# Preparation of a graph layer kernel: keys one tile ahead, stores of normed rows left out

## What was changed

- Keys: the product with Wk alternates between banks 3 and 7, and each engine's order is turned so that the product, the relu and the exponential of tile t+1 come before the key sums of tile t. Normed rows rotate through three tiles instead of two.
- The normed rows are no longer stored in `xn_d`. Layer 1 loads rows of x instead, and ScalarE norms them in place (`row_normed`), with one more activation per window.
- SyncE issues no stores of normed rows. Its stash stores are no longer tied to the tiles: the groups of scaled rows are put behind 100, 110, 120, 130, 138, 138, 143 and 143 stash stores.
- The rows of part one are scaled two per tile from tile 34 on. Seven tiles of rows move from ScalarE to VectorE. Two stash gathers on GpSimd move ahead of two casts, and the degree work of VectorE runs one tile further ahead.

The diff, cut to its core:

```diff
 EARLY_STASH = 6
-LEAD_STASH, STASH_PER_TILE = 8, 2
+BEFORE_ROWS = (100, 110, 120, 130, 138, 138, 143, 143)
 DEG = USES
...
 CUTS = (0, 4 * XG, 6 * XG, W)
-H_DVE = CUTS[2]
+H_DVE = CUTS[2] - XG
+SCALE_FROM = 34
 RSQRT_BITS = 0x5F3759DF
...
-        xn_d = nc.dram_tensor("xn_d", [(W + 1) * P, D], F32).ap()
         h1_d = nc.dram_tensor("h1_d", [(W + 2) * P, D], F32).ap()
...
         bank = [ctx.enter_context(nc.psum_tensor(f"bank{i}", [P, 512], F32)) for i in range(8)]
+
+        xn_at, key_bank = (*t_b, u8), (3, 7)
...
             sp.wait_ge(s["consts"], N_CONSTS)
-            for table, b in ((xn_d, W), (h1_d, 0), (h1_d, W + 1), (h2_d, W + 1), (self1_d, W + 1), (self2_d, W + 1), (x1_d, W),
+            for table, b in ((h1_d, 0), (h1_d, W + 1), (h2_d, W + 1), (self1_d, W + 1), (self2_d, W + 1), (x1_d, W),
                              (r_d, 0)):
...
-
-            def xn_tile(t):
-                sp.wait_ge(s["xn_done"], t + 1)
-                sp.dma_start(rows(xn_d, t), t_b[t % 2][:, :]).then_inc(s[f"xn_out{t % 2}"], 16)
...
             sp.dma_start(slo_d[P:NSTASH, :], slo_rows[0:NSTASH - P, 1, :]).then_inc(s["blank_out"], 16)
-            group = 0
-            for t in range(W):
-                xn_tile(t)
-                if t == 4:
-                    sp.wait_ge(s["blank_out"], 16 * 10)
-                    low_ids(0)
-                while stored < min(NSTASH, LEAD_STASH + STASH_PER_TILE * t):
-                    stash_rows(stored)
-                    stored += 1
-                if t == CUTS[2] or t == CUTS[2] + 1:
-                    sp.wait_ge(s["h_act"], (group + 1) * XG)
-                    h1_rows(group * XG, XG)
-                    group += 1
-            for g in range(group, H_DVE // XG):
-                sp.wait_ge(s["h_act"], (g + 1) * XG)
-                h1_rows(g * XG, XG)
-                for _ in range(5):
-                    stash_rows(stored)
-                    stored += 1
-            for t, n in ((H_DVE, 4), (H_DVE + 4, XG - 4)):
-                sp.wait_ge(s["h_dve"], t + n - H_DVE)
+            groups = [(g * XG, XG, "h_act", (g + 1) * XG) for g in range(H_DVE // XG)]
+            groups += [(H_DVE, XG, "h_dve", XG), (CUTS[2], 4, "h_dve", XG + 4), (CUTS[2] + 4, XG - 4, "h_dve", 2 * XG)]
+            for (t, n, signal, count), before in zip(groups, BEFORE_ROWS):
+                for i in range(stored, before):
+                    stash_rows(i)
+                    if i == 4 * STAGES:
+                        sp.wait_ge(s["blank_out"], 16 * 9)
+                        low_ids(0)
+                stored = before
+                sp.wait_ge(s[signal], count)
                 h1_rows(t, n)
...
             sp.wait_ge(s["h1_out"], 16 * (W // XG + 1))
-            for b in range(2):
-                sp.wait_ge(s[f"xn_out{b}"], 16 * ((W + 1 - b) // 2))
             while stored < NSTASH:
...
             stash_load(0)
-            sp.dma_start(u1[:, :], rows(xn_d, 0)).then_inc(s["row_in"], 16)
+            sp.dma_start(u1[:, :], rows(x, 0)).then_inc(s["row_in"], 16)
...
             pc.link(pool.tensor_copy(dst_f[:, :], dst_i))
+            for i in range(EARLY_STASH, STAGES):
+                stash(i)
             pc.link(pool.tensor_tensor(wide_s, ew, part[0], ALU.subtract))
...
-            for i in range(EARLY_STASH, NSTASH):
+            for i in range(STAGES, NSTASH):
                 stash(i)
...
-            def xn_tile(t, b, p):
-
-                act.wait_ge(s[f"xn_out{b}"], 16 * p)
-                if not isinstance(t, int):
-                    act.wait_ge(s["kv_acc"], t - 1)
-                act.activation(t_b[b][:, :], xh[:, bass.ds(t, 1), :], ACT.Identity, scale=rstd_all[:, bass.ds(t, 1)],
+            def xn_tile(t, j):
+
+                if not isinstance(t, int) or t >= 3:
+                    act.wait_ge(s["kv_acc"], t - 2)
+                act.activation(xn_at[j % 3][:, :], xh[:, bass.ds(t, 1), :], ACT.Identity, scale=rstd_all[:, bass.ds(t, 1)],
                                bias=shift_all[:, bass.ds(t, 1)]).then_inc(s["xn_done"], 1)
...
-            def key_exp(t):
+            def key_exp(t, j):
                 act.wait_ge(s["k_ps"], t + 1)
-                act.activation(u2[:, :], wide(3), ACT.Relu, scale=-1.0).then_inc(s["k_exp"], 1)
+                act.activation(u2[:, :], wide(key_bank[j % 2]), ACT.Relu, scale=-1.0).then_inc(s["k_exp"], 1)
                 act.wait_ge(s["k_exp"], 2 * t + 1)
...
-            def pair(p, scale=None, out=None, part=1):
-
-                for b in (0, 1):
-                    t = 2 * p + b
-                    key_exp(t)
-                    if scale is not None:
-                        act.wait_ge(s["dis_set"], part)
-                        scaled(scale + 2 * b)
-                    turned(t + 1)
-                    if b == 0 and out is not None:
-                        degrees_out(out)
-                    if not isinstance(t, int):
-                        xn_tile(t + 2, b, p + 1)
-                    elif t + 2 < W:
-                        act.wait_ge(s["kv_acc"], t + 1)
-                        xn_tile(t + 2, b, p + 1)
-                    if scale is not None:
-                        scaled(scale + 2 * b + 1)
+            def tiles(p, scale_from=None):
+
+                for j in range(TURN):
+                    t = TURN * p + j
+                    last = isinstance(t, int) and t == W - 2
+                    if not last:
+                        xn_tile(t + 2, j + 2)
+                    key_exp(t + 1, j + 1)
+                    if not last:
+                        turned(t + 2)
+                    if isinstance(t, int) and t in CUTS[1:-1]:
+                        degrees_out(CUTS.index(t) - 1)
+                    if scale_from is not None and t >= scale_from:
+                        act.wait_ge(s["dis_set"], 1)
+                        scaled(2 * (t - scale_from))
+                        scaled(2 * (t - scale_from) + 1)
...
                 act.copy(zT[:, :, :], half(1)).then_inc(s["z1T_set"], 1)
+
+            def row_normed(w):
+                act.wait_ge(s["row_in"], 16 * (w + 1))
+                act.activation(u1[:, :], u1[:, :], ACT.Identity, scale=rstd_all[:, bass.ds(w, 1)],
+                               bias=shift_all[:, bass.ds(w, 1)]).then_inc(s["xn_set"], 1)
...
                 act.activation(t_a[1][:, :], t_a[0][:, :], ACT.Exp).then_inc(s["q_exp"], 1)
-                act.wait_ge(s["row_in"], 16 * (w + 1))
                 act.wait_ge(s["x1_done"], w)
...
                 if not last:
+                    row_normed(w + 1)
                     stash_scaled(w + 1)
...
+            row_normed(0)
             self_scaled(0)
...
-            def keys(t):
+            def keys(t, j):
...
                 dve.wait_ge(s["kv_acc"], t)
-                dve.scalar_tensor_tensor(out=u1[:, :], in0=wide(3), scalar=0.0, in1=u3[:, :], op0=ALU.max,
+                dve.scalar_tensor_tensor(out=u1[:, :], in0=wide(key_bank[j % 2]), scalar=0.0, in1=u3[:, :], op0=ALU.max,
                                          op1=ALU.add).then_inc(s["k_done"], 1)
...
-                    degrees_sum(t, 1 - b)
-                    aside()
-                    at = (t + 1) * CH if isinstance(t, int) else dve.snap((t + 1) * CH)
-                    degrees_quarter(t + 1, at)
-                    aside()
-                    degrees_weighted(t + 1, b, at)
-                    aside()
-                    keys(t)
+                    keys(t, j)
                     aside()
...
                     degrees_own(t + 1, b)
+                    aside()
+                    degrees_sum(t + 1, b)
+                    aside()
+                    if isinstance(t, int) and t == W - 2:
+                        for _ in range(2 * ROOT_LINKS):
+                            aside()
+                        continue
+                    at = (t + 2) * CH if isinstance(t, int) else dve.snap((t + 2) * CH)
+                    degrees_quarter(t + 2, at)
+                    aside()
+                    degrees_weighted(t + 2, 1 - b, at)
                     aside()
...
             assert TURN * (second + 1) == W - 1
-            degrees_sum(W - 1, 0)
+            def row_scaled(t):
+                dve.tensor_scalar(xh[:, t, 0:D - 1], xh[:, t, 0:D - 1], coef[:, 0, t:t + 1], coef[:, 1, t:t + 1],
+                                  ALU.mult, ALU.add).then_inc(s["h_dve"], 1)
+
+            dve.wait_ge(s["dis_set"], 2)
+            for t in range(H_DVE, CUTS[2]):
+                row_scaled(t)
             last_w = slice(CUTS[2], W)
...
             last_column(len(CUTS) - 2).then_inc(s["dis_set"], 1)
-            for t in range(H_DVE, W):
-                dve.tensor_scalar(xh[:, t, 0:D - 1], xh[:, t, 0:D - 1], coef[:, 0, t:t + 1], coef[:, 1, t:t + 1],
-                                  ALU.mult, ALU.add).then_inc(s["h_dve"], 1)
-            keys(W - 1)
+            for t in range(CUTS[2], W):
+                row_scaled(t)
```

(89 more changed lines are left out.)

## What the kernel has to compute

```python
xn = _layernorm(x, axis=-1)
x = x + _L0_gnn_ref(xn, edge_index, edge_weight, ...) + _L0_mix_ref(xn[None], ...)[0]
x = x + _L0_ffn_ref(_layernorm(x, axis=-1)[None], ...)[0]

# graph part, twice: h = _layer_norm(x); deg = segment_sum(ew, col); dis = rsqrt(deg)
norm = dis[row] * ew * dis[col]
msg = h[row] * norm[:, None]
out = segment_sum(msg, col)

# attention part: sums over all nodes of K and of K times v
Q = elu(q) + 1.0
K = elu(k) + 1.0
KV = einsum('nshd,nshv->nhdv', K, v)
Z = 1.0 / (einsum('nlhd,nhd->nlh', Q, K.sum(axis=1)) + ATT_EPS)
msg = einsum('nlhd,nhdv,nlh->nlhv', Q, KV, Z) * L
```

## Baseline

| | before |
|---|---|
| time, median of 3 runs | 4168.32 us (4165.8 to 4173.82) |
| the profiled execution's own time | 4173.35 us |
| its span | 4171.6 us |
| TensorE matmul busy | 3749.8 us (90%) |
| GpSimd busy | 3022.1 us (72%) |
| VectorE busy | 2679.3 us (64%) |
| ScalarE busy | 1304.9 us (31%) |
| chain that ended last | PE 60%, DMA 13%, DVE 9%, issue 6%, POOL 5%, ACT 5% |

### Its profile

The page is one execution under the profiler, slowest core; times in us unless marked ns, Lnnn a source line. Parts: engine busy times, 40 slices in busy tenths (PEclk is TensorE's granted clock), DMA queues, the critical chain, the costliest instruction groups (busy, mean ns, idle before and its releaser), DMA issues.

```text
span 4171.6 us, 90877 instructions
## 1 busy us (share of the span) xinstructions
PE 3749.8 (90%) x27259; PEld 3103.4 (74%) x27259; DVE 2679.3 (64%) x9741; ACT 1304.9 (31%) x3456; POOL 3022.1 (72%) x3171
## 2 busy tenths in 40 slices
PE   4837888888888888988879999999999999999999
PEld 3525666666666666666658888888888888888888
DVE  7735666667676666676656666666666666666664
ACT  2521111111111111111114444444444444444444
POOL 5557777777777777777747777777777777777773
PEclk9968999899898998898979999999999999999999
DMA  7685554555455555455534444444444444444442
GB/s 232 187 277 154 145 149 144 152 151 151 144 147 147 152 152 151 145 145 149 152 92 120 115 119 116 118 120 116 118 117 119 119 116 118 116 119 120 116 119 64
DMA packets 316958, 573.73 MB, mean 138 GB/s; under 512 B 65993, under 2 KB 215780, under 8 KB 316900
## 3 DMA queue, kind: packets, MB, share of 16 engines
q0 software_dynamic: 150144, 410.19, 35.0%
q1 hardware_dynamic: 166756, 162.93, 12.0%
HBM read 500.30 MB, written 72.56 MB: 137 GB/s over the span
## 4 chain that ended last, share of the span: by engine, by line
PE 60%; DMA 13%; DVE 9%; issue 6%; POOL 5%; ACT 5%; DVEq 1%; SPq 1%; ACTq 0%; POOLq 0%
PE bank L1466 58%; DMA gs<-h_d,src_row 12%; POOL gs L618 5%; DVE ss L1219 2%; PE bank L1492 2%; ACT L823 1%; ACT bank L823 1%; DVE w L1371 1%; DVE rstd L843 1%; DVE rstd L842 1%; DVE rstd L844 1%; ACT w L826 1%; DVE st L851 1%; DVEq L1219 1%; DVE u L1053 0%
## 5 line engine op out<-in xcount | busy, mean ns | idle before, releaser
L618 POOL DMA_INDIRECT gs<-h_d,src_row x2979 | 2853.1, 958 | 931.1 <-issue 563.4
L1466 PE MATMUL bank<-gs,ss 128*128 128x256 f32 x7028 | 1874.9, 404 | 213.2 <-DMA gs<-h_d,src_row 159.6
L1466 PEld LDWEIGHTS bank<-gs,ss 128*128 128x128 f32 x7028 | 1280.6, 196 | 611.6 <-DMA gs<-h_d,src_row 324.6
L1219 DVE TENSOR_SCALAR ss<-iw,dst_all,ew_all 128x128 f32<-128x128 f32 x3514 | 981.4, 355 | 77.7 <-PE bank L1466 62.7
L823 ACT ACTIVATE bank<-bank,eb1c 128x128 f32<-128x128 f32 x1616 | 448.8, 341 | 632.0 <-PE bank L1466 601.9
L1466 PE MATMUL bank<-w,experts 128*128 128x128 f16 x9696 | 608.0, 219 | 0.0
L1466 PE MATMUL bank<-experts,w 128*128 128x256 f16 x4848 | 587.9, 273 | 18.5 <-DVE w L1371 18.3
L1466 PEld LDWEIGHTS bank<-w,experts 128*128 128x128 f16 x9696 | 572.1, 98 | 40.1 <-issue 16.6
L1371 DVE SCALAR_TENSOR_TENSOR w<-bank,w 128x512 f16<-128x512 f32 x404 | 278.2, 689 | 481.7 <-ACT w L826 480.8
L1466 PEld LDWEIGHTS bank<-experts,w 128*128 128x128 f16 x4848 | 459.2, 98 | 82.1 <-issue 19.9
L1365 DVE SCALAR_TENSOR_TENSOR u<-bank,mask_c,u 128x256 f32<-128x256 f32 x404 | 193.0, 478 | 96.0 <-PE bank L1466 94.0
(11 more groups left out here) (292 smaller groups left out, 3374.5 us busy)
## 6 DMA issues: line engine op xcount, KB each, us to landing
gs<-h_d,src_row POOLq DMA_INDIRECT x2979
gs<-stash_d SPq DMA_DIRECT2D x49, 384.0 KB, 4.7
hself<-self_d SPq DMA_DIRECT2D x99, 128.0 KB
slo<-slo_d SPq DMA_DIRECT2D x49, 192.0 KB, 4.2
ew_in<-in_eW SPq DMA_DIRECT2D x49, 168.0 KB, 4.2
out<-u SPq DMA_DIRECT2D x51, 128.0 KB
h_d<-u SPq DMA_DIRECT2D x50, 128.0 KB
self_d<-u SPq DMA_DIRECT2D x50, 128.0 KB
```

Of the source, the lines that this page charges most:

```text
L618: pool.indirect_dma_start(gs[:, n, :], None, table[:, :], bass.IndirectOffsetOnAxis(ap=src_row[:, c:c + 1], axis=0), element_offset=P * D) ...
L1219: m = dve.tensor_scalar(ss[:, u % S_SLOTS, :], iw[:, :], dst_all[:, c], ew_all[:, c], ALU.is_equal, ALU.mult)
L1466: return pe.matmul(out_ap, lhsT, rhs, start=first, stop=last, **kw)
```

## On the chip

Run time went down by 1.2%.

| | before | after |
|---|---|---|
| time, median | 4170.32 us (4165.8 to 4173.82, 4 runs) | 4121.77 us (4120.47 to 4124.5, 4 runs) |
| ratio to before | | 0.9883, 95% interval 0.9871 to 0.9895 |
| span of the profiled execution | 4171.6 us | 4118.9 us |
| last stash gather | 310.58 us | 255.41 us |
| layer 1's first gather | 315.47 us | 264.10 us |

The kernel is 48.6 us faster by the medians. The last two lines of the table come from the spans: 51.4 of the 52.7 us between the two profiled executions are gained before layer 1's first gather, and in this pair the rest of the kernel is as long as before.

What follows compares the result with a forecast made beforehand. The prediction took the stash chain, paced by SyncE's tie to the key tiles, to bound the preparation. Layer 1 starting 58 us earlier, less 3 us for hitches: 4168 - 58 + 3 = 4113 us, range 4093 to 4143.

Steps and rivals of the forecast that it cites:

- the stash, and not the keys, ends the stage: Preparation: the stash chain ends it, last gather at 310.58 us and layer 1 at 315.47; faster keys alone end nothing.
- The pace before the change: Preparation before: 2.03 us per gather up to 244.85 us, tied to key tiles of 3.68 us, then 1.46 us.
- the sum: Whole kernel: 4168 us less 58 us from layer 1's earlier start, plus 3 us, gives 4113 us.
- A second bank: Keys' loop: opens the closed loop of 3.68 us per tile, to an estimated 2.7 us.
- The first scaled rows: Preparation: the second bank readies them near 175 us, which by itself ends nothing.
- Chunk 100: Stash: freed of the tiles, gathers run at about 1.3 us from 51.85 us, so it comes near 173 us.
- The rest: Preparation after chunk 100: 47 chunks, 12.3 MB, and scaled rows, 12.8 MB, at 318 GB/s take 79 us, to 252.
- 4.9 us: End of preparation: time added from 252 us to layer 1's first gather, near 257 us.
- The traffic of the stores of normed rows: Preparation: the 6.4 MB of xn stores went out while DMA stood at 0.60, so dropping them gives nothing more.
- 3 us: Layer 1 and later: total allowed for ScalarE's added activation of about 0.6 us per window and for later hitches.
- The strongest way to the slower side: Layer 1: ScalarE's norm delays stash scaling over 1.3 us in each of 49 windows, giving near 4180 us; slower 0.03.
- The first gather: Start of layer 1: its first gather comes near 257 us, 58 us earlier than the 315.47 before.

## Afterwards

### Why the prediction was right

It forecast 4113 us, between 4093 and 4143, and the kernel took 4121.77 us. The main cause of the measured outcome is the one it named: the preparation ends with a chain of gathers and stores through eight staging tiles, and SyncE, which stores them, issued two of those stores behind each tile's store of normed rows. In the kernel before SyncE waited 108.9 us for normed rows between 72 and 311 us. Once the stash stores no longer stood behind them, GpSimd's waits for a staging tile fell from 89.8 to 17.2 us, and layer 1's first gather moved from 315.47 to 264.10 us. With SyncE's part of the change alone, and the keys' code as it was, it came at 272.33 us and the kernel stood at 0.9907 of before, against 0.9883 (0.9871 to 0.9895) with the whole change.

Point by point:

- That the stash, and not the keys, ends the stage was right for the kernel before (last keys at 255.07 us, last stash gather at 310.58) and for the changed one. But the two parts are not additive. With each stash store waiting for its tile's normed rows again and the fast keys kept, but still no stores of normed rows, the first gather came at 275.87 us: two stores per 2.74 us tile are 1.37 us per chunk, hardly more than the 1.35 us at which GpSimd gathers when nothing holds it. So either part alone brings about four fifths of the gain, 43.1 us or 39.6 us, and the prediction, which gave all of it to SyncE, overlooked that faster tiles also loosen the tie.
- The pace before the change was misread in two places. Counted from the first, the gather at 244.85 us is chunk 110 and not chunk 102, so a gather cost 193.0 / 103 = 1.87 us up to there and 65.7 / 37 = 1.78 us behind it, not 2.03 and 1.46. And the keys took 3.38 us per tile up to 181 us; 3.68 us hold only beside the scaling of rows. Two stores per 3.38 us tile are 1.69 us per chunk, so the tie is there, but weaker than was said. Neither number enters the sum, which is why the forecast did not suffer from them.
- A second bank was to open the keys' loop to 2.7 us per tile; measured 2.74 us. The first scaled rows were to be ready near 175 us: the seventh tile of rows, which completes the first group, was at 176.8, and SyncE came for it at 182.73. Beside SyncE's part, the second bank, the new order and the earlier scaling together are worth 8.2 us before layer 1, since without them SyncE waits until 193.13 us for the first group. No run separates the three.
- Chunk 100 was to come near 173 us, at 1.3 us per gather. It came at 178.54 us, at 1.35 us per gather.
- The rest was to take 79 us, for 25.2 MB at 318 GB/s. It took 76.9 us to the last gather, at 307 GB/s and a DMA share of 0.94, with part of the scaled rows still to land: 25.2 MB at 307 GB/s are an estimated 82 us, to 260.6, and SyncE's wait for the scaled rows ended at 261.48. By the Trainium skill, page "DMA: Bandwidth & Descriptors", section Specifications, the HBM limit of one core is about 358 GB/s. This case's traces stay below it in this stretch, but with SyncE's part alone the 10 us from 256 to 266 show 375 GB/s, at a DMA share of 1.06, above that figure, so the traces do not show it as the bound; the measured 307 is the number to reckon with.
- 4.9 us were put down from the last gather to layer 1. That is the term most out of size for its length: it took 8.7 us. The last two groups of scaled rows are now issued at 254.1 to 257.9 us, around the last gather and into full DMA engines, and SyncE waits until 261.48 us for them. Moving SyncE's last four stash stores ahead of that wait shortened the gap to 7.0 us only.
- The traffic of the stores of normed rows was to give nothing more. Right: with 49 stores of the same size put back, without their wait, the first gather came 0.09 us later. Their wait was not free, though: in the kernel before ScalarE waited twice, 6.2 us in all, for such a store to land.
- 3 us were allowed for layer 1 and later hitches. In the profiled pair nothing was lost: from the first gather of layer 1 to the end it is 3854.8 us against 3856.1. Over the eight kernels traced here this part ran from 3853.8 to 3864.9 us, so a cost of 3 us would not show. The strongest way to the slower side, a delay of over 1.3 us in each window, did not come about.

The first gather was forecast at 257 us and came at 264.1: 5.5 us late at chunk 100, 2.1 us gained behind it, and 3.8 us lost ahead of layer 1. So it moved 51.4 us instead of 58, and the medians moved 48.6 us, which the interval (44 to 54 us) does not separate from 51.4.

What is not settled: no run has the fast keys under the whole of the old order, with the stores of normed rows and their wait. One attempt to put the old keys' loop into the changed kernel put the product with Wk behind the turn of the next tile as well. Its loop took 3.85 us and, beside the scaling, 6.8 us per tile, against 3.38 and 3.68 us in the kernel before, and the kernel took 4190.7 us, 1.0024 of before. It shows how sharply this stage turns once SyncE stands in its order for rows that are late, but it does not price the old loop.

### What to carry to other kernels

When a queue is issued in program order and serves a slow loop and a fast one, the fast one runs at the slow loop's pace, and neither engine looks full; look for the buffer whose reuse waits for a store of that queue. Two ways out may be worth nearly the same, and their gains do not add: loosen the order, or speed up the loop that it is tied to. Moving a wait in such an order is safe only if what it waits for is ready by then, so both have to be timed together: here the rows were ready 6 us ahead of SyncE, and in a kernel whose keys were too slow SyncE stood still for 53 us at the same place.

### What the runs showed of the hardware

GpSimd's gathers were slower beside a busy VectorE. From 72 to 178 us, with VectorE busy 93.60 of 106 us, 78 gathers took 1.06 us on average, and 30 of them over 1.1 us; from 245 to 311 us in the kernel before, with VectorE busy 12.86 of 66 us, they took 0.95 us on average and none over 1.1 us. More traffic alone did not change it: with 242 instead of 195 GB/s they took the same 1.06 us. By the Trainium skill, page "GPSIMD Engine Reference", section 1, Specifications, GpSimd shares its SBUF interfaces with VectorE and contends with some forms of its instructions; the traces agree in so far as the gathers were faster where VectorE did less. In the run with the slow keys' loop VectorE was busy 68.60 of the same 106 us, and 83 gathers took 0.97 us on average, three of them over 1.1 us. TensorE and ScalarE did less there too, so the cause is not shown.

The DMA engines had room where the trace shows a share of 0.68: 5.0 MB more in that stretch raised the share to 0.81, and GpSimd made the same 78 gathers in it.
